# Mixture of experts, with each down product eight groups behind its gate and up products and units routed singly

## The chip, the cores and the metric

The kernel runs on one core of one Trainium2 chip. The metric is the device time of one execution in microseconds (us). A core has TensorE (matmuls; PE in the profile), VectorE (DVE), ScalarE (ACT), GpSimd (POOL), SyncE (SP, which here only issues transfers) and 16 DMA engines that share the packets of a transfer among them. The five engines each run their own instructions in order, and wait for each other through semaphores.

## The reference

Two blocks work on `x` of 8 sequences x 256 tokens x 128 features, in f32. Block 0 is a four-layer Mamba and a mixture of experts, block 1 an attention and a mixture of experts. Each half takes a layer norm that is shifted and scaled per sequence, and adds its gated output to `x`. The change concerns the mixtures alone:

```python
h = _layernorm(x) * (1 + cb) + sb
# block 0: 16 experts of width 64, top 2, one shared expert of width 128
p = softmax(h @ router_w); coeff = top-2 probabilities of p at their experts, 0 elsewhere
out = silu(h @ sg) * (h @ su) @ sd + sum_e coeff[:, e] * ((silu(h @ g[e]) * (h @ u[e])) @ d[e])
x = x + gb * out
# block 1: 16 experts of width 32, top 2, two shared experts of width 64;
# the two top probabilities are divided by their sum + 1e-9
```

## The kernel before

The program runs one stage after another: `mamba`, the first `mixture` (tag `f0`, whose tail starts the attention's projections), `attention`, the second `mixture` (tag `f1`, which writes the output). Both mixtures are one function.

**Tiles.** The 2048 tokens are 16 chunks of 128, or 4 *units* (`u`) of 512 (UC = 4 chunks). All 16 experts are computed for all tokens, and an expert that a token didn't choose counts with the coefficient 0. Experts are packed into *groups* of 128 hidden rows: `mo.per` = 2 experts of `mo.f` = 64 rows make R = 8 routed groups in the first mixture, 4 of 32 make R = 4 in the second. The shared expert is one more group, and comes first in each unit, so G = 9 and 5. A step `k` is one group of one unit: 36 steps in the first mixture, 20 in the second.

**One step.** On TensorE `gate_up(k)` multiplies the group's gate and up weights with the unit's normalised transposed tokens `f_hT` into two pairs of PSUM banks, which alternate with `k`. ScalarE takes the silu of the gate bank (`f_sg`). VectorE's `mix(k)` multiplies it by the up bank into `f_it` (of which there are BUFS = 3), which frees the banks for step k + 2, and for a routed group multiplies that by the coefficients `f_cb`. TensorE's `down(k)` then sums four 128-column products into the unit's accumulator. In the program's order TensorE does `down(k - 1)`, `gate_up(k + 1)`, and so on: a down product stands one step behind its own gate and up products, with two steps of those ahead of it.

**Routing.** `stats` and the normalisation (`f_xn`, VectorE for the first 8 chunks, GpSimd for the rest) feed `turned(u)` (TensorE's transposes, ScalarE's shift and scale into `f_hT`), `logits` (the router matmuls), then on VectorE `route` (maxima), `places` (indices, one-hots) and `weights` (the softmax over ScalarE's `exponentials`, and the coefficients `f_oh`). This is done in two halves of 8 chunks (BATCHES), the first half ahead of all steps on VectorE, the second within steps 4 to 6. For each unit `coefficients(u)` transposes `f_oh` to 16 experts x 512 tokens, and ScalarE copies that out of PSUM (`f_cT`).

**Spreading.** The coefficients of one expert are needed on all of its 64 (32) partitions. SyncE's `spread(u)` writes `f_cT` to DRAM (`f_rows`), waits for that, and reads each expert's row of 512 numbers back to its partitions:

```python
for j in range(R):
    for i in range(mo.per):
        sp.dma_start(cb[u % 2][i * mo.f:(i + 1) * mo.f, j, :],
                     rows[u, mo.per * j + i, :].partition_broadcast(mo.f)
                     ).then_inc(s_cb[u % 2][2 * j // R], 16)
```

So a unit takes 16 transfers, of 128 KB (64 KB in the second mixture) each, whose packets are rows of 2048 B. There are two buffers `f_cb`; the spread of unit u >= 2 first waits until unit u - 2 is mixed. A semaphore counts per half of a unit's groups.

**Start.** TensorE begins a mixture with WARM = 10 matmuls of 128 columns on the identity matrix (L1538), whose results nobody reads, and VectorE's residual `add(u)` follows each unit.

Of the kernel before, what the change touches and what calls it, by code (L numbers as in the profile page):

```python
# [5 lines left out]
P = 128  # L6
# [1395 lines left out]
def mixture(nc, ctx, bank, shared, mo, tag, pr=None, out=None):  # L1402
# [8 lines left out]
    BUFS, WARM = 3, 10  # L1411
    HALF = CHUNKS // 2
    BATCHES = (slice(0, HALF), slice(HALF, CHUNKS))
# [4 lines left out]
    s_cb = [[sem(f"cb{p}_{h}") for h in range(2)] for p in range(2)]  # L1418
# [20 lines left out]
    TURN_M = {key: i for i, key in enumerate((("L", 0), ("C", 0), ("C", 1), ("L", 1), ("C", 2), ("C", 3)))}  # L1439
# [33 lines left out]
    def _(g):  # L1473
        for k, own in enumerate(BATCHES):
# [3 lines left out]
        for c in range(HALF, CHUNKS):  # L1478
# [8 lines left out]
    def _(pe):  # L1487
# [8 lines left out]
        def logits(u):  # L1496

            pe.wait_ge(xt_r, u + 1)
            if u % 2 == 0:
                need(pe, pm_r, TURN_M["L", u // 2])  # L1500
            for c in range(UC):
                k = u % 2 * UC + c
                ins = pe.matmul(PM[:, k * EXPERTS:(k + 1) * EXPERTS], hT[:, u, c * P:(c + 1) * P],  # L1503
                                mo.router[:], start=True, stop=True)
            if u % 2 == 1:
                ins.then_inc(pm_w, 1)

        def coefficients(u):

            pe.wait_ge(s_oh, u // 2 + 1)  # L1510
# [5 lines left out]
        def gate_up(k):  # L1516

            if k >= UNITS * G:
                return
# [20 lines left out]
        turned(1)  # L1540
        logits(0)
        logits(1)
        gate_up(0)
        gate_up(1)
        for k in range(UNITS * G):
            if k == 0:
                coefficients(0)
            elif k in (1, 2):
                turned(k + 1)
            if k >= 1:  # L1550
                down(k - 1)
                gate_up(k + 1)
            if k == 1:
                coefficients(1)
            elif k in (3, 4):
                logits(k - 1)
            elif k in (8, 9):
                coefficients(k - 6)
            i = k - (UNITS - 1) * G
            if i >= 0 and pr is not None:  # L1560
# [3 lines left out]
        down(UNITS * G - 1)  # L1564

    @block.scalar
    def _(act):
# [10 lines left out]
        def exponentials(k):  # L1578

            own = BATCHES[k]  # L1580
# [18 lines left out]
        shifted(1)  # L1599
        exponentials(0)  # L1600
        for k in range(UNITS * G):
            silu(k)
            if k < 2:
                turned_coefficients(k)
            if k in (1, 2):
                shifted(k + 1)
            elif k == 6:
                exponentials(1)
            elif k in (8, 9):
                turned_coefficients(k - 6)  # L1610
# [5 lines left out]
    def _(v):  # L1616
# [12 lines left out]
        def route(k):  # L1629

            own = BATCHES[k]
# [11 lines left out]
        def places(k):  # L1643

            own = BATCHES[k]
# [10 lines left out]
        def weights(k):  # L1656

            own = BATCHES[k]
# [17 lines left out]
        def mix(k):  # L1676

            u, g, b, t = k // G, ORDER[k % G], k % 2, it[k % BUFS]
# [552 lines left out]
```

## Time and profile before

| | |
|---|---|
| median of 3 runs | 877.26 us (877.03 to 878.31) |
| the profiled execution | 878.47 us, its span 876.7 us |
| `mamba` | 0 to 473.0 us |
| first mixture | 473.0 to 606.1 us |
| attention | 606.1 to 788.0 us |
| second mixture | 788.0 to 876.7 us |
| busy over the span | PE 82%, DVE 69%, ACT 55%, POOL 36% |
| TensorE's mean granted clock | 0.905 of full speed |

The span is what the trace covers; the 1.8 us between it and the execution's own time lie around it. Busy shares are means over stages that have different limits, so the stages are looked at one by one. In rows of the trace `bank` is a PSUM bank, `L1524` a line of the kernel, `SPq` SyncE's own work of issuing transfers, `<-` in brackets what ended an engine's idle time, and numbers of buffers and the mixture's number are left out of the names (`f_it` stands for all buffers of both mixtures).

### The profile page before, as it was taken

What the parts mean: (1) busy time and instruction counts of PE and PEld (TensorE: products, weight loads), DVE (VectorE), ACT (ScalarE), POOL (GpSimd) and SP (SyncE); (2) the same over time, 40 slices, a digit from 0 to 9 for tenths busy, and PEclk for the clock granted to TensorE, in tenths of its full rate; (3) what the DMA queues carried; (4) which work ended last, traced back from release to release, by engine and by line L of the source; (5) the groups of instructions that cost most, each with busy time, mean ns of one, the idle gap of its engine ahead of it and who ended that gap; (6) DMA issues with size and microseconds to landing.
All of it is one profiled execution on the core that took longest, in us unless ns stands there. A gap on an engine that the chain in (4) does not pass through costs nothing. (4 is left out here: it accounts for less than half of the span.)

```text
span 876.7 us, 15814 instructions
## 1 busy us (share of the span) xinstructions
PE 719.4 (82%) x5477; PEld 451.7 (52%) x5477; DVE 607.1 (69%) x1504; ACT 482.8 (55%) x953; POOL 317.5 (36%) x407
## 2 busy tenths in 40 slices
PE   3277699898988988999745599997889898878887
PEld 3245355555555555555425356654455555545555
DVE  1666888899998989889984355665566666634455
ACT  2166788888888888887631222221455665543321
POOL 2527565555665555555553600024303020004000
PEclk8589999999999999999985799998799999997899
DMA  5301020000010000000000233300000000000222
GB/s 134 147 2 27 7 47 17 6 2 3 17 30 8 2 3 3 2 1 2 3 1 0 90 107 100 96 1 1 0 3 1 1 2 1 1 2 21 79 64 85
DMA packets 33337, 24.56 MB, mean 28 GB/s; under 512 B 17469, under 2 KB 25178, under 8 KB 33258
## 3 DMA queue, kind: packets, MB, share of 16 engines
q1 hardware_dynamic: 30746, 22.75, 9.1%
q10 hardware_dynamic: 2512, 0.79, 0.4%
q8 instruction: 45, 0.74, 0.4%
q14 instruction: 34, 0.28, 0.1%
HBM read 19.73 MB, written 1.31 MB: 24 GB/s over the span
## 5 line engine op out<-in xcount | busy, mean ns | idle before, releaser
L601 PE MATMUL bank<-hnT,wi_all 128*128 128x512 f32 x192 | 119.5, 709 | 20.4 <-DVE cv L1186 9.0
L2128 DVE TENSOR_REDUCE mx<-bank 128x2 f32<-128x512 f32 x128 | 83.8, 687 | 56.7 <-PE bank L1988 56.7
L1186 DVE SCALAR_TENSOR_TENSOR cv<-bank,par,cv 128x510 f32<-128x510 f32 x144 | 107.1, 744 | 15.5 <-ACT cv L908 11.9
L1216 DVE SCALAR_TENSOR_TENSOR eb<-eb,Gs 128x512 f32<-128x512 f32 x128 | 99.1, 796 | 7.3 <-POOL Gs L420 4.5
L2081 ACT ACTIVATE Pt<-bank 128x512 f32<-128x512 f32 x128 | 69.5, 595 | 52.6 <-PE bank L2002 52.5
L1988 PE MATMUL bank<-km,q 32*128 32x256 f32 x512 | 77.6, 420 | 21.0 <-ACT Pt L2081 14.0
L1596 ACT ACTIVATE f_sg<-bank 128x512 f32<-128x512 f32 x56 | 33.5, 598 | 103.1 <-PE bank L1524 99.8
L993 ACT ACTIVATE eb<-bank 128x512 f32<-128x512 f32 x128 | 74.6, 598 | 18.3 <-PE bank L722 17.0
L1533 PEld LDWEIGHTS bank<-moe_down,f_it 128*128 128x128 f32 x448 | 58.9, 198 | 40.5 <-DVE f_it L1688 24.6
L1682 DVE TENSOR_TENSOR f_it<-f_sg,bank 128x512 f32<-128x512 f32 x56 | 38.4, 685 | 59.3 <-PE bank L1524 47.8
L453 POOL TENSOR_TENSOR cv<-cv,prod 128x255 f32<-128x255 f32 (+2 forms) x96 | 73.9, 789 | 8.1 <-ACT cv L908 5.5
L1533 PE MATMUL bank<-moe_down,f_it 128*128 128x128 f32 x448 | 62.6, 285 | 16.9 <-DVE f_it L1688 16.9
L2002 PE MATMUL bank<-qm,km 32*128 32x256 f32 x512 | 73.8, 405 | 0.9 <-ACT Pt L2081 0.9
L908 ACT ACTIVATE cv<-bank,par 128x512 f32<-128x512 f32 x64 | 49.9, 780 | 44.5 <-PE bank L601 44.5
L1988 PEld LDWEIGHTS bank<-km,q 32*128 32x128 f32 x512 | 49.4, 195 | 46.9 <-issue 40.4
L1524 PE MATMUL bank<-f_hT,moe_gate 128*128 128x512 f32 x112 | 62.0, 637 | 0.0
L739 PE MATMUL bank<-eb,dtx 128*32 128x128 f32 x1024 | 48.9, 284 | 15.5 <-DVE eb L1216 15.4
L1524 PE MATMUL bank<-f_hT,moe_up 128*128 128x512 f32 x112 | 60.0, 619 | 0.0
L476 POOL TENSOR_TENSOR yt<-yt,sz 128x256 f32<-128x256 f32 x64 | 52.2, 845 | 1.3
L722 PE MATMUL bank<-cdiag,cTs 128*128 128x512 bf16 x128 | 50.1, 412 | 0.5 <-ACT eb L993 0.5
L739 PEld LDWEIGHTS bank<-eb,dtx 128*32 128x32 f32 x1024 | 22.1, 109 | 53.7 <-DVE eb L1216 31.3
L601 PEld LDWEIGHTS bank<-hnT,wi_all 128*128 128x128 f32 x192 | 33.5, 210 | 31.4 <-DVE cv L1186 12.5
(238 smaller groups left out, 1467.0 us busy)
## 6 DMA issues: line engine op xcount, KB each, us to landing
f_cb<-f_rows SPq DMA_DIRECT2D x64, 128.0 KB, 3.0
f_cb<-f_rows SPq DMA_DIRECT2D x64, 64.0 KB, 2.1
cdiag<-negsel SPq DMA_DIRECT2D x8, 256.0 KB, 2.5
cdiag<-cTs SPq DMA_DIRECT2D x128, 3.0 KB
wi_all<-in_W_in SPq DMA_DIRECT2D x1, 1164.0 KB, 9.9
x_tok<-in_x SPq DMA_DIRECT2D x4, 256.0 KB, 14.6
out_x<-x_tok SPq DMA_DIRECT2D x4, 256.0 KB, 2.4
wo_all<-in_W_out SPq DMA_DIRECT2D x1, 512.0 KB, 7.9
```

The source lines that it names most:

```text
L453: ins = nc.gpsimd.tensor_tensor(acc[:, b, s:], acc[:, b, s:], t[:, b, :SEQ - s], ALU.add)
L601: pe.matmul(bk[:], wi_all[:, layer(m), off:off + P], hnT[m % 2][:], start=True, stop=True).then_inc(w, 1)
L739: ins = pe.matmul(PY[q][32 * r:32 * r + 32, c * P:(c + 1) * P], dtx[n % 2][:, c, h * HD:(h + 1) * HD], eb[D % EBUFS][:, r, :], start=True, ...
L993: nc.scalar.activation(eb[D % EBUFS][:].rearrange("p h t -> p (h t)"), PDk[D % 2][:], ACT.Exp).then_inc(pd_r[D % 2], 1)
L1186: ins = V.scalar_tensor_tensor(acc[:, :, s:], src[:, :, :SEQ - s], par[:, layer(m), j:j + 1], acc[:, :, s:], ALU.mult, ALU.add)
L1216: V.scalar_tensor_tensor(e[:], e[:], 1.0, Gs[n % 2][:, i // 2, None, :].to_broadcast([P, 4, CHUNK]), ALU.min, ALU.mult).then_inc(s_M, 1)
L1524: pe.matmul(bk[:], wt_[:, g, :], hT[:, u, :], start=True, stop=True).then_inc(w, 1)
L1533: ins = pe.matmul(PAcc[u % 2][:, c * P:(c + 1) * P], it[k % BUFS][:, c * P:(c + 1) * P], mo.down[:, g, :], start=(i == 0 and c == 0), stop ...
L1988: return pe.matmul(PN[H % NB][:, c * SEQ:(c + 1) * SEQ], pr.q[u % 2][s][rows, off + c * P:off + (c + 1) * P], pr.km[u % 2][s][j][rows, off ...
L2002: return pe.matmul(PT[H % TB][:, c * SEQ:(c + 1) * SEQ], pr.km[u % 2][s][j][rows, off + c * P:off + (c + 1) * P], qm[s][rows, :], start=Tr ...
L2081: nc.scalar.activation(Pt[H % HALF][:].rearrange("p c t -> p (c t)"), PT[H % TB][:], ACT.Exp).then_inc(t_r[H % TB], 1)
L2128: V.tensor_reduce(mx[s][:, :, col], PN[H % NB][:].rearrange("p (c t) -> p c t", c=2), AX.X, ALU.max).then_inc(n_r[H % NB], 1)
```

## The change

`down(k - 8)` now follows `gate_up(k)` on TensorE (LAG = 8), with ten buffers `f_it`. VectorE's `mix` is cut in two: `product(k)` multiplies gate by up as soon as both are there, and `mix(k)` multiplies by the coefficients seven steps later. Units are routed as (0), (1), (2, 3) in place of two halves, with transposes, logits and coefficient transposes at steps that two tables give. VectorE normalises 4 chunks instead of 8, GpSimd 12. The warm-up is three matmuls of 512 columns over the tokens in place of ten of 128. And a group's coefficients are spread by one transfer with a repeated source, over all 128 partitions, with a semaphore for each pair of groups.

```diff
-    BUFS, WARM = 3, 10
-    HALF = CHUNKS // 2
-    BATCHES = (slice(0, HALF), slice(HALF, CHUNKS))
+    N = UNITS * G
+    LAG, WARM = 8, 3
+    BUFS = LAG + 2
+    BATCHES = ((0,), (1,), (2, 3))
+    TURN_AT, LOGITS_AT = {1: 2, 2: 4, 3: 6}, (1, 6, 11)
...
-    s_cb = [[sem(f"cb{p}_{h}") for h in range(2)] for p in range(2)]
+    s_cb = [[sem(f"cb{p}_{h}") for h in range(R // 2)] for p in range(2)]
...
             for j in range(R):
-                for i in range(mo.per):
-                    sp.dma_start(cb[u % 2][i * mo.f:(i + 1) * mo.f, j, :],
-                                 rows[u, mo.per * j + i, :].partition_broadcast(mo.f)
-                                 ).then_inc(s_cb[u % 2][2 * j // R], 16)
+                src = rows[u, mo.per * j:mo.per * (j + 1), None, :].to_broadcast([mo.per, mo.f, UNIT])
+                sp.dma_start(cb[u % 2][:, j, :], src).then_inc(s_cb[u % 2][j // 2], 16)
...
         for k in range(WARM):
-            pe.matmul(PAcc[k % 2][:, 0:P], shared.ident[:], shared.ident[:], start=True, stop=True)
+            pe.matmul(PAcc[k % 2][:], shared.ident[:], shared.x_tok[:, 0:UC, :], start=True, stop=True)
         turned(0)
...
+        for k in range(N + LAG):
+            if k < N:
+                gate_up(k)
+            if k >= LAG:
+                down(k - LAG)
+            for u in range(1, UNITS):
+                if k == TURN_AT[u]:
+                    turned(u)
+            for b, units in enumerate(BATCHES):
+                at = k - LOGITS_AT[b]
+                if at == 0:
+                    logits(b)
+                if 0 <= at - 4 < len(units):
+                    coefficients(units[at - 4])
...
-        def mix(k):
-
-            u, g, b, t = k // G, ORDER[k % G], k % 2, it[k % BUFS]
+        def product(k):
+
+            b, t = k % 2, it[k % BUFS]
             v.wait_ge(up_w, k + 1)
             v.wait_ge(gate_r, k + 1)
             need(v, s_down, k - BUFS + 1)
             V.tensor_tensor(t[:], sg[b][:], PUp[b][:], ALU.mult).then_inc(up_r, 1)
+
+        def mix(k):
+
+            u, g, t = k // G, ORDER[k % G], it[k % BUFS]
             v.wait_ge(up_r, k + 1)
             if g == R:
+                need(v, s_mix, k)
                 v.sem_inc(s_mix, 1)
             else:
-                v.wait_ge(s_cb[u % 2][2 * g // R], 16 * mo.per * R // 2 * (u // 2 + 1))
+                v.wait_ge(s_cb[u % 2][g // 2], 32 * (u // 2 + 1))
                 V.tensor_tensor(t[:], t[:], cb[u % 2][:, g, :], ALU.mult).then_inc(s_mix, 1)
...
+        for k in range(N + LAG):
+            if k < N:
+                product(k)
+            if k >= LAG - 1 and k - LAG + 1 < N:
+                mix(k - LAG + 1)
+            done = k - LAG
+            if done >= G and done % G == 0:
+                add(done // G - 1)
+            for b, units in enumerate(BATCHES):
+                at = k - LOGITS_AT[b]
+                if at == 0:
+                    route(b)
+                elif at == 1:
+                    places(b)
+                elif at == 2:
+                    weights(b)
```

ScalarE's loop follows the same tables: `silu(k)`, then the shift of a unit, the exponentials one step after `logits`, the copy of the coefficients four steps after.

What stands in a row on TensorE at the first mixture's start, before, from the last two of the ten warm-up matmuls on (L1538 warm-up, L1493 transposes of tokens, L1503 router, L1524 gate and up; numbers of banks and of the mixture are kept here):

```order
L1538 MATMUL bank5<-ident 128x128
L1538 MATMUL bank6<-ident 128x128
L1493 MATMUL bank4<-ident,f0_xn 128x128 x8
L1503 MATMUL bank7<-moe0_router,f0_hT 128x16 x8
L1524 MATMUL bank0<-f0_hT,moe0_gate 128x512
L1524 MATMUL bank2<-f0_hT,moe0_up 128x512
L1524 MATMUL bank1<-f0_hT,moe0_gate 128x512
L1524 MATMUL bank3<-f0_hT,moe0_up 128x512
```

The same place after the change, up to the first router matmuls (L1537 warm-up, L1495 transposes of tokens, L1523 gate and up, L1505 router):

```order
L1537 MATMUL bank5<-x_tok,ident 128x512
L1537 MATMUL bank6<-x_tok,ident 128x512
L1537 MATMUL bank5<-x_tok,ident 128x512
L1495 MATMUL bank4<-ident,f0_xn 128x128 x4
L1523 MATMUL bank0<-f0_hT,moe0_gate 128x512
L1523 MATMUL bank2<-f0_hT,moe0_up 128x512
L1523 MATMUL bank1<-f0_hT,moe0_gate 128x512
L1523 MATMUL bank3<-f0_hT,moe0_up 128x512
L1505 MATMUL bank7<-moe0_router,f0_hT 128x16 x4
```

Gate and up products have moved ahead of the router, which takes four matmuls for one unit and no longer eight for two. Before the change two pairs stood ahead of the first coefficient transposes; now it is six, and the first down product stands behind the ninth pair.

On SyncE, the end of `mamba` (its last transfers, of 3 rows of 4 pieces of 128 numbers) and the beginning of the first mixture before, where `f_rows` is the first unit's write and `f_cb` its spread:

```order
L317 DMA cdiag<-cTs 3x4x128 x48
L47 UNCONDITIONAL_BRANCH
L1442 UNCONDITIONAL_BRANCH
L1447 DMA f_rows<-f_cT 16x512
L1453 DMA f_cb<-f_rows 64x512 x16
```

And after:

```order
L317 DMA cdiag<-cTs 3x4x128 x48
L47 UNCONDITIONAL_BRANCH
L1446 UNCONDITIONAL_BRANCH
L1451 DMA f_rows<-f_cT 16x512
L1457 DMA f_cb<-f_rows 128x1x512 x8
```

The order of a unit's write and its spread, which repeats for the other units, is the same; sixteen transfers to 64 partitions have become eight to 128 (in the second mixture sixteen to 32 partitions have become four to 128).

On VectorE after the change, the first routed product with coefficients (L1685; L1674 is silu by up), with the routing of the second unit around it:

```order
L1674 TENSOR_TENSOR f0_it7<-f0_sg1,bank3 128x512
L1640 MAX_INDEX f0_idx<-f0_top,f0_lg 128x8 x4
L1642 CAST f0_idf<-f0_idx 128x32
L1644 TENSOR_TENSOR f0_oh0<-iota,f0_idf 128x64
L1644 TENSOR_TENSOR f0_oh1<-iota,f0_idf 128x64
L1674 TENSOR_TENSOR f0_it8<-f0_sg0,bank2 128x512
L1685 TENSOR_TENSOR f0_it1<-f0_it1,f0_cb0 128x512
L1653 TENSOR_REDUCE f0_z0<-f0_ex 128x4
```

Nine products of silu by up now stand ahead of the first product with `f_cb`, where two and the routing of two units stood before; whatever follows it in the row, the routing of later units among it, is done after it.

## Rows read from the trace of the kernel before

**Rows 1.** Windows: engine busy us (instructions), then clock, DMA share, GB/s; first stretches stages.

```profile
473.00:606.10 133.10, 117.20 (x536) 75.22 (x536) 70.76 (x207) 36.68 (x60) 32.72 (x38) 0.93 0.21 65
...
788.00:876.70 88.70, 72.36 (x324) 47.35 (x324) 44.37 (x156) 22.75 (x37) 9.52 (x10) 0.88 0.22 61
545.00:575.00 30.00, 30.00 (x143) 19.25 (x142) 17.39 (x29) 6.79 (x12) 0.00 (x0) 1.00 0.23 71
```

**Rows 2.** Chain ending last, second mixture: start us, us, what.

```profile
822.70 0.80 PE bank L1503 x8
823.50 0.99 PE bank L1533 x8
...
840.65 0.45 PE bank L1513 x4
...
841.78 3.45 DMA f_rows<-f_cT
...
848.44 2.15 DMA f_cb<-f_rows
...
852.60 1.72 PE bank L1524 x4
854.32 0.89 PE bank L1533 x8
```

**Rows 3.** Waits: waiter <- releaser: total us, count, longest us.

```profile
DVE f_it L1688 <- DMA f_cb<-f_rows: 18.6, 3, 9.7
```

**Rows 4.** Timeline, first mixture's start: start us, us, engine, line, what [idle <-releaser].

```profile
473.06 4.61 PE L1538 MATMUL bank<-ident 128*128 128x128 f32 x20 [6.85 <-PEq L47]
...
477.46 1.06 PE L1493 MATMUL bank<-ident,f_xn 128*128 128x128 f32 x4
...
478.62 1.02 ACT L1574 ACTIVATE f_hT<-bank,f_shift 128x256 f32<-128x256 f32 x2 [16.73 <-PE bank L1493]
...
482.74 2.06 PE L1524 MATMUL bank<-f_hT,moe_gate 128*128 128x512 f32 x2
...
489.68 0.36 SPq L1447 DMA_DIRECT2D f_rows<-f_cT  x1
...
493.18 10.29 SPq L1453 DMA_DIRECT2D f_cb<-f_rows  x16
...
500.85 0.69 DVE L1688 TENSOR_TENSOR f_it<-f_it,f_cb 128x512 f32<-128x512 f32 x1 [9.74 <-DMA f_cb<-f_rows]
```

**Rows 5.** Timeline of TensorE: last down of the first, then of the second mixture.

```profile
601.36 1.95 PE L1533 MATMUL bank<-moe_down,f_it 128*128 128x128 f32 x16
...
871.48 1.16 PE L1533 MATMUL bank<-moe_down,f_it 128*128 128x128 f32 x8 [0.61 <-DVE f_it L1688]
```

**Rows 6.** Timeline of ScalarE around the second softmax of the first mixture.

```profile
516.08 1.28 ACT L1582 ACT_TABLE_LOAD   x1
517.38 0.32 ACT L1582 ACTIVATE f_ex<-f_ex 128x136 f32<-128x136 f32 x1
```

**Rows 7.** DMA, 101 to 108.8 us: packets by size; issues.

```profile
DMA packets 121, 0.04 MB, mean 5 GB/s; under 512 B 120, under 2 KB 120, under 8 KB 120
...
cdiag<-cTs SPq DMA_DIRECT2D x8, 3.0 KB
```

**Rows 8.** DMA, 494.4 to 505.6 us: sixteen spreads, a write; queue: packets, MB, share of 16.

```profile
DMA packets 1313, 2.14 MB, mean 191 GB/s; under 512 B 272, under 2 KB 272, under 8 KB 1312
...
q1 hardware_dynamic: 1312, 2.13, 59.2%
```

**Rows 9.** DMA, 37.2 to 40.2 us: 128-row transfers of 256 KB with the queue full.

```profile
DMA packets 539, 1.01 MB, mean 335 GB/s; under 512 B 48, under 2 KB 48, under 8 KB 539
...
q1 hardware_dynamic: 539, 1.01, 89.9%
```

**Rows 10.** Timeline of SyncE's queue: the issue of six of those transfers.

```profile
36.34 3.81 SPq L305 DMA_DIRECT2D cdiag<-negsel  x6
```

**Rows 11.** DMA issues of the whole span: count, KB each, median us to landing.

```profile
f_rows<-f_cT SPq DMA_DIRECT2D x8, 32.0 KB, 2.6
```

More of the change, by code:

```diff
@@ L1473, in _ @@
     def _(g):
-        for k, own in enumerate(BATCHES):
+        for k, own in enumerate((slice(0, UC), slice(UC, CHUNKS))):
             g.wait_ge(s_var, k + 1)
@@ L1477, in _ @@
         g.wait_ge(s_rstd, 2)
-        for c in range(HALF, CHUNKS):
+        for c in range(UC, CHUNKS):
             ins = nc.gpsimd.tensor_scalar(xn[:, c, :], shared.x_tok[:, c, :], bna[:, c, 0:1], rstd[:, c:c + 1],
@@ L1494, in turned, with logits @@
             ins.then_inc(xt_w, 1)
[L1496 to L1506, printed above, removed]
+        def logits(k):
+            need(pe, pm_r, TURN_M["L", k])
+            for u in BATCHES[k]:
+                pe.wait_ge(xt_r, u + 1)
+                for c in range(UC):
+                    i = (u - BATCHES[k][0]) * UC + c
+                    ins = pe.matmul(PM[:, i * EXPERTS:(i + 1) * EXPERTS], hT[:, u, c * P:(c + 1) * P],
+                                    mo.router[:], start=True, stop=True)
+            ins.then_inc(pm_w, 1)
         def coefficients(u):
-            pe.wait_ge(s_oh, u // 2 + 1)
+            pe.wait_ge(s_oh, next(k for k, units in enumerate(BATCHES) if u in units) + 1)
             need(pe, pm_r, TURN_M["C", u])
@@ L1537, in _ @@
         for k in range(WARM):
-            pe.matmul(PAcc[k % 2][:, 0:P], shared.ident[:], shared.ident[:], start=True, stop=True)
+            pe.matmul(PAcc[k % 2][:], shared.ident[:], shared.x_tok[:, 0:UC, :], start=True, stop=True)
         turned(0)
[L1540 to L1558, printed above, removed]
+        for k in range(N + LAG):
[12 more added lines that the diff above has]
+                    coefficients(units[at - 4])
             i = k - (UNITS - 1) * G
-            if i >= 0 and pr is not None:
+            if 0 <= i < G and pr is not None:
                 if i == 0:
@@ L1563, in _ @@
                 pr.start_tensor(pe, PM, i)
-        down(UNITS * G - 1)
     @block.scalar
@@ L1598, in _ @@
         shifted(0)
-        shifted(1)
-        exponentials(0)
-        for k in range(UNITS * G):
+        for k in range(N):
             silu(k)
[L1603 to L1610, printed above, removed]
+            for u in range(1, UNITS):
+                if k == TURN_AT[u]:
+                    shifted(u)
+            for b, units in enumerate(BATCHES):
+                at = k - LOGITS_AT[b]
+                if at == 1:
+                    exponentials(b)
+                if 0 <= at - 4 < len(units):
+                    turned_coefficients(units[at - 4])
             i = k - (UNITS - 1) * G
@@ L1709, in _ @@
         v.wait_ge(s_rstd, 1)
-        for c in range(HALF):
+        for c in range(UC):
             ins = V.tensor_scalar(xn[:, c, :], shared.x_tok[:, c, :], bna[:, c, 0:1], rstd[:, c:c + 1],
                                   ALU.subtract, ALU.mult)
-            if c % UC == UC - 1:
-                ins.then_inc(s_xn, 1)
-        stats(BATCHES[1])
+        ins.then_inc(s_xn, 1)
+        stats(slice(UC, CHUNKS))
         v.wait_ge(shared.s_w2, 16 * shared.late)
-        route(0)
-        places(0)
-        weights(0)
-        for k in range(UNITS * G):
-            mix(k)
-            u, i = k // G, k % G
-            if i == 0 and u >= 1:
-                add(u - 1)
-            if k == 4:
-                route(1)
-            elif k == 5:
-                places(1)
-            elif k == 6:
-                weights(1)
-            if u == UNITS - 1 and pr is not None:
+        for k in range(N + LAG):
[6 more added lines that the diff above has]
+                add(done // G - 1)
+            for b, units in enumerate(BATCHES):
+                at = k - LOGITS_AT[b]
+                if at == 0:
[4 more added lines that the diff above has]
+                    weights(b)
+            i = k - (UNITS - 1) * G
+            if 0 <= i < G and pr is not None:
                 pr.start_vector(v, PM, i)
```

16 lines of the change are left out of this document (8 added, 8 removed).

## The prediction

> **What bounds the kernel now.** I read the page's stage view first. Stretch by stage [rows 1]: the first mixture takes 133.1 us (473.0 to 606.1), the second 88.7 us (788.0 to the end); the change touches nothing outside these 221.8 us. In the middle of the first (545 to 575) TensorE is busy 30.00 of 30.00 us at full clock. Then the chain that ended last [rows 2]: one group of units costs 1.72 us of gate and up matmuls and 0.89 us of down matmuls, so 2.61 us; the reader should see that this pattern repeats to the end, broken by a pair of transfers (f_rows, then f_cb) at 841.8 to 850.6. The waits [rows 3] give the price of such breaks: VectorE waited three times, 18.6 us in all, for f_cb, 9.7 us at the longest. The order of time at the start of the first mixture [rows 4] shows why: 4.6 us of warm-up, first gate matmul at 482.7, coefficients written to DRAM (f_rows) at 489.7, spread back (f_cb) from 493.2, first routed product at 500.9, with TensorE stopped meanwhile. The last down ends at 603.3 in the first mixture and 872.6 in the second [rows 5].
>
> So there is slack to win. 36 groups of 2.61 us are 94.0 us, and 11.5 us more are transposes (3 x 0.45), router matmuls (4 x 0.90: 0.80 in [rows 2], and the down behind them 0.10 longer), coefficient transposes (4 x 0.45) and the attention's first projections placed there (0.45 + 4 x 0.86 + 0.89). That is at most 105.5 of the 120.6 us between 482.7 and 603.3.
>
> **The change, part by part.** *Order of work.* One unit is normalised and routed at first, so gate_up(0) moves forward: three 512-column warm-up matmuls at half clock (six halves of 0.86 us, twice the 0.43 that is a quarter of 1.72) end at 478.2 instead of 477.7, transposes and shift take 2.1 us more [rows 4], so it starts at 480.3 instead of 482.7. Downs follow eight groups later. Six groups of gate and up (10.3), one router (0.9), two transposes (0.9), a wait for the softmax table and its return on ScalarE (two loads of 1.28 us around 0.32 [rows 6], of which I let 0.85 reach TensorE through the fourth silu) and a wait of 0.45 for the one-hots on VectorE put the first coefficient transposes at 493.6 and the coefficients in SBUF at 494.8. Writing them takes 3.5 us, as it did before (489.7 to 493.2 [rows 4]): the first f_cb transfer is issued at 498.3. By then TensorE is in the eighth of the eight groups that it can do ahead; if the first pair of coefficient tiles landed within 5 us, almost nothing would wait.
>
> *The transfers.* This decides. Before, each expert's row was spread to 64 (second mixture 32) partitions by its own transfer; now one transfer of 256 KB spreads two (four) rows over 128 partitions. The source's outer count becomes 2 (4), with a repeat of 64 (32) inside; the destination's is 128. How many DMA engines run one transfer can be read off: each engine ends its share with one small completion packet. A window with eight transfers of 3 rows by 4 pieces [rows 7] has 120 packets under 512 B: 96 pieces and 24 completions, three per transfer. A window of sixteen 64-row transfers and one 16-row write [rows 8] has 272 small packets: sixteen for each of 17. So the outer count sets it up to 16: three rows, three engines. No row shows two sides that differ. I take the smaller, two engines and four, because in every transfer of these rows an engine had whole outer rows of both sides, and a source of two outer rows makes two such shares.
>
> The Trainium skill (DMA: Bandwidth & Descriptors, section Why a DMA increments its semaphore by 16 and not by 1) says that the engine count is the largest number up to 16 that divides the slowest dimension of both sides; by that rule it is two here and the sum below stands, and by the destination's 128 rows alone it would be the 851 us of the first rival. The three completions agree with it; unequal sides are shown by no run here.
>
> Price of a 2048 B row on one engine. In [rows 8] 59.2% of 16 engines over 11.2 us is 106 us for 1040 rows: 102 ns, with each engine starved between transfers. With the queue always full [rows 9], 89.9% of 16 over 3.0 us for 491 rows is 88 ns. From the issue pitch of the same transfers [rows 10], 3.81 us for six, eight rows per engine: 79 ns. The new queue holds 512 rows per engine at a time and never starves, so I take 88; 79 and 102 are the ends.
>
> First mixture: a unit is 8 transfers of 64 rows per engine, 512 x 88 ns = 45.1 us; four units 180.2. All go through one SP queue, and a unit's f_rows write stands behind the unit before it, so nothing overlaps: four starts of 2.6 us [rows 11] are 10.4. 498.3 + 180.2 + 10.4 = 688.9. Behind the last pair stand two products (1.4) and the last down, at half clock (1.8): 692.1 against 603.3, **+88.8 us**. TensorE's 94 us of groups, the table loads, the extra VectorE chains and the warm-up all hide under the 180 and cost nothing. In-order VectorE is what carries the wait: the product that waits for f_cb stands ahead of later products of gate and up, so TensorE, which may not overwrite their banks, stops too. The tail to the attention stays as it is.
>
> Second mixture, which starts 315.0 us after the first: coefficients at 810.5 (weights are normalised there, 0.75 us more). A unit is 4 transfers of 32 rows per engine, 11.3 us; four units 45.1 + 10.4 of starts. TensorE's 13.1 us per unit and the 13.9 us of transfers alternate rather than add. With transfers alone as the chain it ends at 869; with each unit's start waiting for its coefficient transposes some 4.5 us later, 873.5 against 872.6: **+1 us**, between -4 and +8 (102 ns adds 7).
>
> Sum: +90. The profiled execution took 878.5 (span 876.7), 1.2 above the median of 877.3; taken off the median's own scale, 877.3 + 90 = **967 us**. With 79 ns 944 (-18 and -5), with 102 ns 1004 (+29, +7).
>
> **Rivals.** *All 16 engines run each transfer* (the destination's 128 rows decide). Then 256 KB takes about 0.7 us of every engine, the first pair lands near 502.5, and the design works: 480.3 + 105.5 + waits of 4.3 (table loads 1.6, one-hots 0.5, VectorE's routing of the last two units 0.8, attention's first normalisation 1.4) = 590.1, -13.2; the second mixture 795.3 + 59.0 (20 x 2.61 and 6.8 as above without the attention) + 5.5 (table loads 1.6, one-hots 1.2, routing 1.8, residual adds 0.9) = 859.8, -12.8. That gives 877.3 - 26.0 = **851 us**, the case on the other side. For it: 128-row transfers ran at 335 GB/s [rows 9]. Against it: three completions [rows 7]. It decides from four engines on in the first mixture: 22.5 us a unit ends at 602, no loss; from eight the transfers are hidden.
>
> *Two engines per transfer, but other ones each time*: eight transfers run side by side at full rate, only the first pair comes later (64 x 88 ns + 2.6 = 8.2 us after issue, 506.5, against 503): 3.5 us in the first mixture and some 2.5 in the second, **857 us**. Speaking against it: nothing in the rows shows which engines.
>
> *Two engines run twice as fast each when the others rest* (44 ns): first mixture 602, second -10: **866 us**. The 79 ns pitch with all 16 at work leaves room for that in principle, but 102 ns at 59% load says that load is not what slows them.
>
> *The change does nothing*: the stall for f_cb is only moved; this needs the transfers at about four engines in both mixtures, 875 to 879.
>
> **How the numbers follow.** Few engines 0.74; all sixteen 0.17; rotating 0.05; twice as fast 0.02; nothing 0.02. The likeliest gives 967, with 944 to 1004 as its own range. Because 0.24 lies on the other side, the range that should hold 8 in 10 reaches from 849 to 1001. Within 0.2% (1.8 us, about what a measurement of this kernel can tell from no change) 0.02; faster 0.23; slower 0.75.
>
> **What would show it.** Right: in the first mixture the DMA share falls to about 0.12 (two of sixteen) at 40 to 50 GB/s while the stage grows to some 222 us; VectorE's routed product waits for f_cb about 11 us per pair; a window over one unit shows few small packets per transfer; the granted clock is at the lower level through most of it; the second mixture stays near 89 us. The small steps: first gate near 480.3, first coefficient write near 494.9. Wrong: f_cb landing within 3 us of issue and a TensorE row in the first mixture that is full from the eighth group on; then the stage is near 119 us. What would make it wrong is the engine count alone; the rest moves it by less than 40 us.

## The result, and the profile after

The changed kernel takes 960.88 us (median of 4 runs, 959.25 to 963.77) where the kernel before takes 877.78 (median of 4): a ratio of 1.0945, 95% interval 1.0911 to 1.098. Its profiled execution has a span of 959.6 us, 82.9 more than before.

The stage view of the changed kernel, its first mixture, a stretch inside it, and its second mixture (columns as in [rows 1]):

```profile
473.95:685.02 211.07, 142.21 (x523) 86.97 (x523) 69.97 (x218) 41.15 (x65) 34.99 (x42) 0.82 0.11 41
515.00:540.00 25.00, 21.98 (x84) 13.20 (x82) 10.42 (x45) 7.05 (x10) 0.00 (x0) 0.82 0.14 52
867.65:959.60 91.95, 72.28 (x310) 46.24 (x310) 44.47 (x168) 27.88 (x42) 12.71 (x14) 0.87 0.17 59
```

The first mixture has grown from 133.7 to 211.1 us (the 133.1 of [rows 1] stop 0.6 us before the attention's first score matmul, which ends the stage here) and the second from 88.7 to 92.0; in the middle of the first TensorE is busy 21.98 of 25 us at a granted clock of 0.82, where it was full at 1.00. Over the whole stage the DMA engines are busy 0.11 and move 41 GB/s, where it was 0.21 and 65.

The start of the first mixture (compare [rows 4]):

```profile
481.24 1.12 PE L1523 MATMUL bank<-f_hT,moe_gate 128*128 128x512 f32 x2 [1.17 <-ACT f_hT L1567]
...
495.96 0.36 SPq L1451 DMA_DIRECT2D f_rows<-f_cT  x1
...
498.44 30.57 SPq L1457 DMA_DIRECT2D f_cb<-f_rows  x8
...
511.63 0.69 DVE L1685 TENSOR_TENSOR f_it<-f_it,f_cb 128x512 f32<-128x512 f32 x1 [7.52 <-DMA f_cb<-f_rows]
...
512.37 2.07 PE L1532 MATMUL bank<-moe_down,f_it 128*128 128x128 f32 x8 [8.02 <-DVE f_it L1685]
```

Up to the issue of the first spread all goes as the order of the program says: gate and up matmuls start 7.3 us after the warm-up's start instead of 9.7, and VectorE is through nine products of silu by up when its first routed product waits 7.52 us. TensorE, which does ten groups of gate and up and the shared expert's down product ahead of the first routed one, then waits 8.02. The products that open the next pairs of groups, on VectorE:

```profile
522.18 0.69 DVE L1685 TENSOR_TENSOR f_it<-f_it,f_cb 128x512 f32<-128x512 f32 x1 [3.82 <-DMA f_cb<-f_rows]
...
532.72 0.69 DVE L1685 TENSOR_TENSOR f_it<-f_it,f_cb 128x512 f32<-128x512 f32 x1 [1.22 <-DMA f_cb<-f_rows]
...
543.25 0.69 DVE L1685 TENSOR_TENSOR f_it<-f_it,f_cb 128x512 f32<-128x512 f32 x1 [4.50 <-DMA f_cb<-f_rows]
```

The pairs come 10.5 us apart (511.63, 522.18, 532.72, 543.25), whatever the engines do between. SyncE's queue shows why no unit can start before the last one is through: it is held 30.6 us by the issue of eight transfers, and a unit's write (L1451) lands only when the spread in front of it has drained: the write issued at 529.07 is followed by the spread that waits for it 14.3 us later, where the first unit's took 2.5.

```profile
529.07 5.11 SPq L1451 DMA_DIRECT2D f_rows<-f_cT  x1
543.34 30.51 SPq L1457 DMA_DIRECT2D f_cb<-f_rows  x8
573.89 5.12 SPq L1451 DMA_DIRECT2D f_rows<-f_cT  x1
587.96 30.75 SPq L1457 DMA_DIRECT2D f_cb<-f_rows  x8
```

A unit's spread follows the one before by 44.9 us (543.34 - 498.44) and 44.6. The packets of one unit's spreads and one write, 498.4 to 543.3 us:

```profile
DMA packets 1075, 2.16 MB, mean 48 GB/s; under 512 B 32, under 2 KB 32, under 8 KB 1072
...
q1 hardware_dynamic: 1072, 2.13, 12.8%
```

This answers to [rows 8]. There are 32 small packets: 16 for the write of 16 rows, and 16 for eight spreads, so two to a transfer; the share of 12.8% is about two engines of sixteen (12.5%). In the second mixture, where a transfer has four outer rows, a window over one unit's four transfers (891.3 to 904.5 us) has sixteen small packets, four to a transfer, and a share of 20.8%:

```profile
DMA packets 529, 1.07 MB, mean 81 GB/s; under 512 B 16, under 2 KB 16, under 8 KB 528
...
q1 hardware_dynamic: 528, 1.05, 20.8%
```

In the list of waits, the row of [rows 3] now reads:

```profile
DVE f_it L1685 <- DMA f_cb<-f_rows: 96.6, 22, 9.3
```

It was 18.6 us in three waits. The last down products, of [rows 5], here of the first and the second mixture:

```profile
678.15 3.46 PE L1532 MATMUL bank<-moe_down,f_it 128*128 128x128 f32 x16 [6.93 <-DVE f_it L1685]
...
951.71 3.78 PE L1532 MATMUL bank<-moe_down,f_it 128*128 128x128 f32 x16 [1.54 <-DVE f_it L1685]
```

From the start of its mixture the first one's end has moved from 130.2 us to 207.7 (681.6 - 473.9), the second one's from 84.6 to 87.8. In the second mixture the chain that ended last shows what adds 3.3 us there:

```profile
922.20 1.55 DMA f_rows<-f_cT
...
927.97 9.63 DMA f_rows<-f_cT
...
939.35 11.52 DMA f_cb<-f_rows
```

The third unit's write landed in 1.55 us. The last unit's took 9.63, because it was issued behind the third unit's spread (923.82 to 926.15; one transfer of the output stands between), whose last pair VectorE had at 936.9. The last spread then took another 11.5.

Of the 82.9 us, 77.4 lie in the first mixture and 3.3 in the second. The other 2.2 are in `mamba` and the attention, which the change doesn't touch: over the runs below `mamba` ends between 472.7 and 476.3 us and the attention takes 181.1 to 182.7, so they differ by as much with no cause in the code. That is also why the experiments are read by the time of the two mixtures beside the ratio.

### The profile page after: what moved, and what is told of

Its sections match the earlier page's. It is cut to its first block and busy times, and to the rows that moved or that the text cites. A ratio compares the mean times of both kernels' runs of the same rounds, so it can differ in the third digit from the quotient of the medians.

```text
span 959.6 us, 15716 instructions
## 1 busy us (share of the span) xinstructions
PE 747.6 (78%) x5449; PEld 465.2 (48%) x5449; DVE 605.9 (63%) x1524; ACT 492.0 (51%) x963; POOL 323.9 (34%) x415
## 5 line engine op out<-in xcount | busy, mean ns | idle before, releaser
L1532 PE MATMUL bank<-moe_down,f_it 128*128 128x128 f32 x448 | 75.9, 327 | 76.3 <-DVE f_it L1685 76.3
L1532 PEld LDWEIGHTS bank<-moe_down,f_it 128*128 128x128 f32 x448 | 70.3, 235 | 106.5 <-DVE f_it L1685 94.3
L1589 ACT ACTIVATE f_sg<-bank 128x512 f32<-128x512 f32 x56 | 33.3, 598 | 126.0 <-PE bank L1523 123.2
L1685 DVE TENSOR_TENSOR f_it<-f_it,f_cb 128x512 f32<-128x512 f32 x48 | 33.0, 696 | 96.6 <-DMA f_cb<-f_rows 96.6
L1674 DVE TENSOR_TENSOR f_it<-f_sg,bank 128x512 f32<-128x512 f32 x56 | 38.1, 684 | 71.6 <-PE bank L1523 62.0
L1987 PEld LDWEIGHTS bank<-km,q 32*128 32x128 f32 x512 | 49.9, 196 | 47.7 <-issue 40.7
L1523 PE MATMUL bank<-f_hT,moe_gate 128*128 128x512 f32 x112 | 65.9, 674 | 4.1 <-ACT f_hT L1567 2.3
L1523 PE MATMUL bank<-f_hT,moe_up 128*128 128x512 f32 x112 | 62.2, 639 | 0.0
L1382 POOL TENSOR_TENSOR at_rstd<-at_var,mhalf 128x4 f32<-128x4 f32 (+1 forms) x2 | 3.3, 1666 | 156.6 <-DVE at_var L1367 156.6
```

What stands on the lines that cost most here:

```text
L1523: pe.matmul(bk[:], wt_[:, g, :], hT[:, u, :], start=True, stop=True).then_inc(w, 1)
L1532: ins = pe.matmul(PAcc[u % 2][:, c * P:(c + 1) * P], it[k % BUFS][:, c * P:(c + 1) * P], mo.down[:, g, :], start=(i == 0 and c == 0), stop ...
L1987: return pe.matmul(PN[H % NB][:, c * SEQ:(c + 1) * SEQ], pr.q[u % 2][s][rows, off + c * P:off + (c + 1) * P], pr.km[u % 2][s][j][rows, off ...
```

## Experiments

Each ratio is to the kernel before on the same chip, with its 95% interval. The table gives the two mixtures in the profiled execution, from their first matmul to the attention's first score matmul (L1988 before) and to the end of the span.

| run | median us | ratio | first mixture | second | sum |
|---|---|---|---|---|---|
| before | 877.8 | | 133.7 | 88.7 | 222.3 |
| the change | 960.9 | 1.0945 (1.0911 to 1.098) | 211.1 | 92.0 | 303.0 |
| e1, spread per expert | 864.9 | 0.982 (0.9803 to 0.9836) | 123.2 | 83.3 | 206.5 |
| e2, new spread alone | 961.7 | 1.0923 (1.0901 to 1.0945) | 213.7 | 90.0 | 303.7 |
| e3, outer count 64 | 860.5 | 0.9767 (0.974 to 0.9794) | 123.2 | 78.2 | 201.4 |
| e4, 33 and 31 rows | 976.2 | 1.1086 (1.1053 to 1.1119) | 222.6 | 93.5 | 316.1 |
| e5, four buffers | 862.4 | 0.9833 (0.9806 to 0.9861) | 123.3 | 80.0 | 203.2 |
| e6, one warm-up matmul | 861.8 | 0.9848 (0.9799 to 0.9897) | 123.5 | 80.0 | 203.4 |
| e7, five behind | 892.1 | 1.015 (1.0108 to 1.0192) | 131.4 | 101.7 | 233.2 |
| e8, before with e3's spread | 872.1 | 0.9943 (0.992 to 0.9967) | 130.2 | 83.4 | 213.7 |
| e9, halves | 862.0 | 0.9815 (0.9787 to 0.9843) | 129.3 | 74.1 | 203.4 |
| e10, two queues | 959.6 | 1.0923 (1.0884 to 1.0963) | 209.2 | 93.6 | 302.8 |
| e11, single, then halves | 856.1 | 0.9734 (0.9715 to 0.9753) | 123.2 | 74.0 | 197.3 |
| e12, e3 again | 860.5 | 0.98 (0.9773 to 0.9827) | 122.6 | 78.7 | 201.4 |

**Is it the transfers? Taken out of the change (e1), put alone into the kernel before (e2).**

```diff
# e1, against the change
-                src = rows[u, mo.per * j:mo.per * (j + 1), None, :].to_broadcast([mo.per, mo.f, UNIT])
-                sp.dma_start(cb[u % 2][:, j, :], src).then_inc(s_cb[u % 2][j // 2], 16)
+                for i in range(mo.per):
+                    sp.dma_start(cb[u % 2][i * mo.f:(i + 1) * mo.f, j, :],
+                                 rows[u, mo.per * j + i, :].partition_broadcast(mo.f)
+                                 ).then_inc(s_cb[u % 2][j // 2], 16)
... (VectorE's wait counts follow)
# e2 makes the opposite edit in the kernel before, with its semaphore for each half
```

> The changed kernel with the spread as it was before: one transfer per expert, to 64 (32) partitions, sixteen to a unit; everything else of the change stays. Theory A (a transfer runs on as many engines as its source has outer rows, two or four): the whole loss is in the transfers, so this gives 851 us (847 to 859), f_cb lands within 5 us of its issue, and TensorE's row is full from the eighth group on. Rival B (the new order itself costs: downs eight groups behind, four more table loads, more routing on VectorE): 930 to 960 us, little better than the change.

> The kernel before with the new spread alone: one transfer per group with the repeated source. Theory A: the first mixture becomes a chain of four units of 44.9 us (the pitch in the trace of the change) from 493.2 us on, ends some 73 us later, the second loses 3 to 8: 955 us (945 to 968). Rival B: the transfers are not what costs, 875 to 885 us.

e1 turns the loss into a gain (0.982), and VectorE's waits for `f_cb` come to 4.9 us in two, both in the second mixture, instead of 96.6 in 22. e2 loses all that the change loses: 303.7 us in the mixtures against 303.0. So the transfers carry the whole loss, and with them the new order of the work is worth nothing. Two sizes were off: e1's 865 lies above its range of 847 to 859, and in e2 the second mixture lost 1.3 us where 3 to 8 were expected (the first lost 80.1, not 73).

**Is it the outer count, or the size and shape of the transfer? (e3)** The transfers stay eight of 256 KB to a unit of the first mixture, but each takes one place of two neighbouring groups.

```diff
-            for j in range(R):
-                src = rows[u, mo.per * j:mo.per * (j + 1), None, :].to_broadcast([mo.per, mo.f, UNIT])
-                sp.dma_start(cb[u % 2][:, j, :], src).then_inc(s_cb[u % 2][j // 2], 16)
+            each = rows[u].rearrange("(j i) d -> i j d", i=mo.per)
+            for h in range(R // 2):
+                for i in range(mo.per):
+                    sp.dma_start(cb[u % 2][i * mo.f:(i + 1) * mo.f, 2 * h:2 * h + 2, :],
+                                 each[i, 2 * h:2 * h + 2, :].partition_broadcast(mo.f)
+                                 ).then_inc(s_cb[u % 2][h], 16)
... (VectorE's wait counts follow)
```

> The changed kernel with transfers of the same number and size in the first mixture (eight of 256 KB to a unit, packets of 2048 B, three-dimensional on both sides), but each takes one place of two neighbouring groups, so that the outer count is 64 (32) on both sides in place of 2 (4). Theory A: sixteen completions per transfer, 256 KB in about 1 us, 851 us (846 to 860). Rival C (it is the size of the transfer, or the issue of a pattern with a repeat, which SyncE held 30.6 us for eight): the first mixture stays near 200 us and the time at 930 to 965 us.

The packets of the first unit's eight spreads, 500.4 to 511.8 us, with the queue's share:

```profile
DMA packets 1152, 2.11 MB, mean 185 GB/s; under 512 B 127, under 2 KB 127, under 8 KB 1150
...
q1 hardware_dynamic: 1150, 2.10, 82.1%
```

127 small packets in the window, so sixteen to a transfer but one, and 82.1% of sixteen engines. The same bytes in as many transfers now take SyncE 5.6 us and land in time:

```profile
500.47 5.56 SPq L1458 DMA_DIRECT2D f_cb<-f_rows  x8
...
506.20 0.69 DVE L1688 TENSOR_TENSOR f_it<-f_it,f_cb 128x512 f32<-128x512 f32 x1
...
506.94 1.16 PE L1535 MATMUL bank<-moe_down,f_it 128*128 128x128 f32 x8 [0.41 <-DVE f_it L1688]
```

The first routed product starts 5.7 us after the first issue, TensorE waits 0.41 us for it, and the middle of the mixture is full again at full clock:

```profile
515.00:540.00 25.00, 25.00 (x122) 16.11 (x122) 17.28 (x60) 9.44 (x14) 0.00 (x0) 1.00 0.75 170
```

In the first mixture the size and number of the transfers, the packet size and the number of dimensions are those of the change. What differs is the outer count, and with it the order of the rows (64 partitions by two groups instead of 128 by one). Rival C is out. SyncE's long issue was not the cost of a pattern with a repeat either: in the change's second mixture four transfers of that kind and of the same size were issued in 2.38 us. It is held where eight transfers have to drain through two engines. The time, 860.5 us, is half a microsecond above the forecast range.

Eight times the engines did not give eight times the rate. By the measure of [rows 8] (share x 16 engines x window, over the rows), a row took 12.8% of 16 x 44.9 us over 1040 rows, 88 ns, with two engines at work, and 82.1% of 16 x 11.4 us over 1024 rows, 146 ns, with sixteen. The number of engines at work alone does not decide it, as [rows 9] has 88 ns with sixteen on other transfers; why a row of this spread costs more stays open.

**How does the count follow from the shape? (e4)** e1 with each expert's transfer cut in two.

```diff
# against e1, inside its loops over j and i
+                    cut = {64: 33, 32: 20}[mo.f]
+                    for lo, hi in ((0, cut), (cut, mo.f)):
+                        sp.dma_start(cb[u % 2][i * mo.f + lo:i * mo.f + hi, j, :],
+                                     rows[u, mo.per * j + i, :].partition_broadcast(hi - lo)
+                                     ).then_inc(s_cb[u % 2][j // 2], 16)
... (VectorE's wait counts follow)
```

> The first experiment with each expert's transfer cut in two: 33 and 31 rows in the first mixture, 20 and 12 in the second; the bytes are the same. If an engine count is the largest number up to 16 that divides the outer count, 33 rows run on 11 engines and 31 on one: 12 completions per expert, 16 x 31 x 82 ns = 41 us to a unit, 940 us (925 to 960); the second mixture has 22 per expert (10 and 12) and loses nothing. If it is simply the smaller of 16 and the outer count: 32 completions per expert in the first mixture, 28 in the second, and 850 to 862 us.

Packets of one unit in the first mixture (16 experts, and the 16 completions of a write) and in the second (16 experts):

```profile
DMA packets 1250, 2.15 MB, mean 45 GB/s; under 512 B 208, under 2 KB 208, under 8 KB 1248
...
DMA packets 865, 1.07 MB, mean 72 GB/s; under 512 B 352, under 2 KB 352, under 8 KB 864
```

208 - 16 = 192 is 12 per expert, 11 for 33 rows and 1 for 31; 352 is 22 per expert, 10 for 20 rows and 12 for 12. So the count is the largest divisor of the row count up to 16, and 31 rows run on one engine. In e4 the repeat stands outermost as in e3, so it is the count and not the place of the repeat. Where the two sides differ, 2 or 4 against 128, the smaller side divides the larger, so no run here tells the smaller side from a divisor of both. The time missed the forecast on the far side (976 against 925 to 960), for two reasons. The unit's pitch is 48.1 us, where the expectation's 16 x 31 rows of 82 ns and a start of 2.9 make 43.6:

```profile
498.33 36.72 SPq L1459 DMA_DIRECT2D f_cb<-f_rows  x32
...
546.39 36.08 SPq L1459 DMA_DIRECT2D f_cb<-f_rows  x32
```

496 rows on the one engine at 82 ns are 40.7 us; with the 3 rows that it also has of each 33, 544 are 44.6, and 2.9 us of start make 47.5. This fits two halves that do not run on different engines, each transfer's share beginning on the same one; e10 asks that directly. And in the second mixture the issue of 32 transfers holds SyncE 11.8 to 13.3 us to a unit, and the chain that ended last runs through those of the last unit: it takes 93.5 us, where e1's took 83.3.

**Which engines? (e10)** The change, with the odd groups of two units issued from ScalarE's queue.

```diff
-            for j in range(R):
+            for j in (range(R) if u >= 2 or out is not None else range(0, R, 2)):
...
+                if at == 5 and b < 2 and out is None:
+                    act.wait_ge(s_rows, 16 * (b + 1))
+                    for j in range(1, R, 2):
+                        src = rows[b, mo.per * j:mo.per * (j + 1), None, :].to_broadcast([mo.per, mo.f, UNIT])
+                        act.dma_start(cb[b % 2][:, j, :], src).then_inc(s_cb[b % 2][j // 2], 16)
```

> The changed kernel with its two-row transfers, but in the first mixture the odd groups of the units 0 and 1 are issued from ScalarE's queue, one step after its copy of the coefficients; units 2 and 3 as in the change. If every transfer with two outer rows runs on the same two engines, whichever queue it comes from: the units 0 and 1 still take 42 us each, the DMA share stays at 0.12, and the time is that of the change within 8 us, 953 to 969 us (ScalarE waiting in its queue adds nothing to a path that waits for the transfers anyway). If engines are dealt out per queue or per transfer: the share is 0.25 in those units, each takes half the time, and the first mixture ends some 40 us earlier, 915 to 930 us.

While both queues (q1 SyncE's, q10 ScalarE's) have transfers under way:

```profile
DMA packets 370, 0.75 MB, mean 50 GB/s; under 512 B 4, under 2 KB 4, under 8 KB 370
...
q10 hardware_dynamic: 184, 0.37, 6.6%
q1 hardware_dynamic: 186, 0.38, 6.5%
```

Two queues share 13.1% between them and move 50 GB/s, where one moved 48, and the units still follow each other by 43.0 and 44.5 us: they use the same two engines. The Trainium skill (DMA: Bandwidth & Descriptors, section Why a DMA increments its semaphore by 16 and not by 1) states that a transfer that SyncE or ScalarE issues runs, if it uses k engines, on the lowest-numbered k of the core's 16. e4 and e10 agree, in that all shares pile up on the same ones; no row here gives an engine's number.

**What is each other part worth, with transfers that work?** e8 is the kernel before with e3's spread and a semaphore for each pair of groups.

> The kernel before with the spread of the third experiment (eight transfers of 64 outer rows by two groups, a semaphore for each pair of groups) and nothing else of the change. If the gain of the third experiment lies in the transfers themselves and their finer semaphores: the first product waits for two transfers instead of eight, some 3 us less at three waits, 868 us (864 to 872). If it lies in the order (downs eight behind, units routed singly): 874 to 878 us.

It came between the two forecasts, with 8.6 us less in the mixtures (222.3 to 213.7; 6.3 by the medians of the whole kernel, 878.4 to 872.1): VectorE's three waits for f_cb are 11.1 us instead of 18.6. The rest of the change taken together (order, routing by units, normalisation, warm-up) adds 12.3 to that (213.7 to 201.4 of e3), where it added nothing on top of the slow transfers.

e7 is e3 with `LAG = 5`.

> The third experiment with downs five groups behind instead of eight. The first pair of coefficients lands when TensorE has done eight groups ahead almost to the microsecond (a wait of 0.4 us in the trace of the third experiment), so with three groups less ahead it should stop for some 3 x 1.72 = 5 us at the start of each mixture: 8 to 10 us more than the third experiment, 867 us (863 to 872). Rival: the lag is worth nothing beyond five groups, 858 to 862 us.

Against e3 the first mixture lost 8.2 us and the second 23.5, together three times the forecast. In the second mixture:

```profile
DVE f_it L1688 <- DMA f_cb<-f_rows: 21.7, 3, 7.4
```

```profile
810.00:830.00 20.00, 14.25 (x54) 9.64 (x53) 6.46 (x26) 6.23 (x9) 0.00 (x0) 0.74 0.21 55
830.00:850.00 20.00, 14.34 (x59) 10.24 (x58) 7.79 (x30) 2.38 (x4) 0.00 (x0) 0.75 0.19 55
```

The three waits are those of the first three units; the fourth is routed together with the third. Each of these units has its router matmuls one step into its five groups, so that its first routed down product now stands five groups behind them, some 13 us of TensorE's work at the prediction's 2.61, and eight in e3. From the router matmuls (798.47, 820.73 and 844.65) to the first routed product (817.25, 842.03 and 868.65) it takes 18.8 to 24.0 us. So the lead is too short once for every such unit and not once for the mixture, as the expectation had it, and over the stretches shown TensorE has a mean granted clock of 0.74 and 0.75.

e6 is e3 with `WARM = 1`.

> The third experiment with one warm-up matmul of 512 columns in place of three. The tokens are normalised 2.2 us before the warm-up ends, so if the warm-up only stands in the way, each mixture begins up to 2.2 us earlier: 2 to 4 us less than the third experiment. Rival: without it TensorE's clock rises later, the first groups run at half clock for longer, and the time is the same or up to 3 us more.

There is no gain. In e6, then in e3, the first gate matmul and the first 17 us of the first mixture:

```profile
475.98 1.12 PE L1498 MATMUL bank<-ident,f_xn 128*128 128x128 f32 x4 [0.84 <-DVE f_xn L1711]
478.26 2.08 PE L1526 MATMUL bank<-f_hT,moe_gate 128*128 128x512 f32 x2 [1.17 <-ACT f_hT L1570]
```

```profile
473.10:490.00 16.90, 14.89 (x37) 7.11 (x38) 7.07 (x45) 6.64 (x10) 13.87 (x17) 0.71 0.00 0
```

```profile
483.37 1.13 PE L1526 MATMUL bank<-f_hT,moe_gate 128*128 128x512 f32 x2 [1.17 <-ACT f_hT L1570]
```

```profile
476.25:493.00 16.75, 15.58 (x42) 7.54 (x43) 7.16 (x45) 6.84 (x11) 13.72 (x17) 0.84 0.00 0
```

The first gate matmul does start earlier, 5.2 us after the mixture's start instead of 7.1, but on the lower level of the clock (2.08 us for its row instead of 1.13), and the stretch is granted 0.71 instead of 0.84. The first mixture takes 123.5 us, against 123.2 and 122.6 in e3 and e12: what the warm-up costs it gives back.

e5 is e3 with four coefficient buffers in the second mixture.

```diff
+    NCB = 2 if out is None else UNITS
-            if u >= 2:
-                sp.wait_ge(s_mix, (u - 1) * G)
+            if u >= NCB:
+                sp.wait_ge(s_mix, (u - NCB + 1) * G)
# and the four store(u) behind all spread(u); one semaphore per unit
```

> The third experiment (outer count 64) with four coefficient buffers in the second mixture in place of two, so that the last unit's write and spread no longer wait until the second unit is mixed, and with the output's transfers behind all spreads (and one semaphore per unit there). In the trace of the third experiment the last unit's coefficients stood ready at 837.7 us, its write was issued at 842.1 and its spread at 845.3, and VectorE's last products then held TensorE 4.3 us in four waits. If that chain sets the end of the second mixture: 2 to 4 us less than the third experiment, ratio 0.973 to 0.975 where that had 0.977. Rival: VectorE's own products set the end, and the time is that of the third experiment within 1 us.

No gain: the write and the spread of the last unit left 60.6 and 63.7 us after the mixture's start at 778.45, where e3's spread left after 64.1.

```profile
839.03 0.42 SPq L1454 DMA_DIRECT2D f_rows<-f_cT  x1
...
842.14 3.59 SPq L1461 DMA_DIRECT2D f_cb<-f_rows  x8
```

The last unit's coefficients stood ready at 835.4 (a copy of 0.59 us from 834.81), but SyncE was held until 839.0 by the eight issues of the unit before. It is this row on SyncE, not the buffers, that sets the last spread. One effect is mixed in: with one semaphore per unit the first product waits for all eight transfers, and the waits for f_cb are 4.9 us in three, where e3 has 3.0 in two.

e9 is e3 with the units routed in halves.

```diff
-    BATCHES = ((0,), (1,), (2, 3))
-    TURN_AT, LOGITS_AT = {1: 2, 2: 4, 3: 6}, (1, 6, 11)
+    BATCHES = ((0, 1), (2, 3))
+    TURN_AT, LOGITS_AT = {1: 0, 2: 4, 3: 6}, (1, 8)
```

> The third experiment (outer count 64) with units routed in two halves, (0, 1) and (2, 3), as before the change, in place of (0), (1), (2, 3); the downs stay eight groups behind. If routing units singly is needed for the lag to hide the first spread: VectorE's routing of eight chunks instead of four brings the first coefficients some 2 to 3 us later than the eight groups last, TensorE stops there in both mixtures, and the time is 3 to 8 us more than the third experiment's, a ratio of 0.980 to 0.986. Rival: two loads of ScalarE's table fewer per mixture and less small work on VectorE make up for it, ratio 0.974 to 0.979.

The ratio is that of the first forecast, but only one mixture behaves so: the first loses 6.2 us against e3, the second gains 4.1. In the first, TensorE waits 4.55 us for the one-hots of eight chunks:

```profile
501.55 1.02 PE L1517 MATMUL bank<-ident,f_oh 128*16 128x128 f32 x4 [4.55 <-DVE f_oh L1669]
```

In the second, the last unit's spread leaves 54.0 us after the mixture's start, where e3's left after 64.1.

So e11 takes single units in the first mixture and halves in the second, and e12 is e3 on the same chip.

```diff
+    if out is not None:
+        BATCHES, TURN_AT, LOGITS_AT = ((0, 1), (2, 3)), {1: 0, 2: 4, 3: 6}, (1, 8)
```

> The third experiment with the second mixture routed in two halves, (0, 1) and (2, 3), the first still in (0), (1), (2, 3). The traces gave 123.2 us for the first mixture with single units (129.3 with halves) and 74.1 us for the second with halves (78.2 with single units). If the two stages are independent, this is the best of both: 4 us less than the third experiment on the same chip, some 856 us, ratio to the kernel before 0.970 to 0.975.

> The third experiment once more, on the chip of the run above, since kernels on different chips differ by some 0.3%: ratio to the kernel before 0.976 to 0.982, some 4 us above the run above.

Both came as expected, 856.1 and 860.5 us. e11 is the fastest kernel here, 2.7% (2.5 to 2.9) faster than the one before.

## Why the prediction was right, and where its steps were off

Forecast were 967 us and +90; measured are 960.9 and +83.1, inside the likeliest case's own range. The mechanism held; a part of the closeness is luck, as the two mixtures alone took 80.7 us more where the sum had 89.8, and 2.2 us came from stages that the change doesn't touch.

- **Two engines to a transfer.** Right: two completions per transfer, a share of 12.8% (forecast 0.12), 48 GB/s (40 to 50). e3 and e4 show that it is the outer count, and e4 that on equal sides the count is the largest divisor up to 16, as the section of the Trainium skill named in the prediction has it. The choice of the smaller side was made by reasoning from equal sides; the change's own windows, 2 and 4 rows against 128, are the rows that were missing.
- **The order of time up to the first spread.** Close: first issue 24.5 us after the mixture's start, forecast 25.2.
- **The price of a row.** Off: 88 ns was taken, and the pairs, 128 rows per engine, come every 10.5 us, which is 82. Over 2048 rows that is 12 us, nearly all of the miss of 11.4 in the first mixture (forecast +88.8, measured +77.4). The 79 ns from the issue pitch [rows 10] were nearer than the share of a busy window [rows 9]: the share of this kernel's window gives 88 ns too, 6 more than its pitch. A start between units, 44.9 - 42.1 = 2.8 us, was sized well at 2.6.
- **Second mixture, +1.** Measured +3.3, within -4 to +8, but the chain has another end: the sum let coefficients and transfers alternate evenly, and what adds is the last unit's write behind the third unit's spread (9.63 us), then its spread (11.5).
- **"VectorE's routed product waits for f_cb about 11 us per pair."** Wrong as a wait: 11 is the pitch. The waits in the first mixture's start are 7.52, 3.82, 1.22 and 4.50 us, since products, downs and routing fill the rest.
- **"The granted clock is at the lower level through most of it."** Wrong: its mean over the mixture is 0.82, and a mean of 0.75 would be half and half. TensorE was busy for 142.2 of the 211.1 us, and between the waits it worked partly at the full level.
- **All sixteen engines: 851 us.** As a mechanism borne out by e3, but the size was some 6 to 9 us too kind: 0.9767 and 0.98 of 877.3 are 857 and 860. The first mixture gains 10.5 us (forecast 13.2), the second 10.4 (12.8). In the first, at the end, the down products wait 0.49 and 1.74 us for VectorE, and in the second VectorE waits 3.0 us for f_cb; the sum had neither. Its 0.7 us of every engine for 256 KB was low as well: eight rows at e3's 146 ns are 1.2 us.
- **Rotating engines, engines twice as fast.** Both fall as priced: the share stays at two engines with one queue and with two, and a row costs 82 ns with fourteen engines at rest, not 44. But the reason given, that load is not what slows the engines, is not borne out for this spread: by the measure that gave 102 a row costs 88 ns here and 146 in e3 with sixteen at work.

## What to carry to other kernels

Read the two access patterns of a transfer before its size: the outer count decides how many engines share it, and a repeat that leaves two rows outermost, or a row count such as 31, leaves two engines or one of sixteen at work (48 GB/s for the change's spread, 185 over the window of e3's). Put the largest repeat outermost, and count the completions in the profile. An order of work that hides a wait is worth only what the transfer behind it leaves: here nothing with two engines, 12.3 us with sixteen (the rest of the change taken together).

## What the runs showed of the hardware that was not expected

- Transfers from two queues, each of two outer rows, share the same two engines (6.5% and 6.6% together, 50 GB/s), and the issuing engine is held while they drain: SyncE 30.6 us for eight, ScalarE 15.6 for four.
- A 2048 B row of this spread cost an engine less in the runs in which few engines worked: 82 ns by the pitch with two (128 rows in 10.5 us), about 83 with one that carries most of the work (e4: 544 rows in 48.1 us less a start of 2.9); by the share of a window 88 ns with two and 146 with sixteen (e3). Other transfers had 88 with sixteen [rows 9], so the cause is not shown.
- In the first mixture the warm-up's 512-column matmuls gave back what they cost: with two fewer the first gate matmul started some 2 us earlier, the first 17 us had a mean granted clock of 0.71 instead of 0.84, and the stage took 123.5 us against 123.2.
